# Two-layer graph attention on 4096 nodes: the flag from folded weights, x1 read back early, gathers in the values' buffer, plain stores

**Profiler page.** The page is one execution under the profiler, slowest core; times in us unless marked ns, Lnnn a source line. Parts: engine busy times, 40 slices in busy tenths (PEclk is TensorE's granted clock), DMA queues, the critical chain, the costliest instruction groups (busy, mean ns, idle before and its releaser), DMA issues.

```text
span 1725.3 us, 25036 instructions
## 1 busy us (share of the span) xinstructions
PE 1632.9 (95%) x7817; PEld 741.9 (43%) x7817; DVE 1189.5 (69%) x2509; ACT 425.0 (25%) x942; POOL 182.2 (11%) x197
## 2 busy tenths in 40 slices
PE   6899999999999999999999999999999999999932
PEld 3334444444444444444444444444444444444410
DVE  4988597766777777777777777777777777777422
ACT  2233322222222222222222222222222222222200
POOL 1333300000000000000000000000000000000161
PEclk9999999999999999999999999999999999999966
DMA  6455445555555555555555555555555555553569
GB/s 231 104 134 165 128 136 132 121 117 122 122 125 126 121 124 120 122 123 127 122 122 127 128 128 128 128 128 128 128 122 123 123 126 127 120 122 81 141 181 191
DMA packets 412032, 225.11 MB, mean 130 GB/s; under 512 B 345696, under 2 KB 345696, under 8 KB 411872
## 3 DMA queue, kind: packets, MB, share of 16 engines
q1 hardware_dynamic: 405216, 207.96, 50.4%
q0 software_dynamic: 6784, 16.78, 4.4%
HBM read 107.22 MB, written 33.56 MB: 82 GB/s over the span
## 4 chain that ended last, share of the span: by engine, by line
PE 85%; DVE 7%; issue 3%; POOL 2%; DMA 1%; ACT 0%; SPq 0%; POOLq 0%; DVEq 0%; ACTq 0%
PE bank L1005 84%; POOL ht L522 1%; DVE rows L697 1%; DVE h1t L709 1%; DVE ht L994 1%; DVE stats L686 1%; DVE rows L702 1%; DMA h1t<-h1s 1%; DVE ci L869 0%; DVE cm L866 0%; DVE rows L871 0%; POOL rstd L480 0%; PE bank L1018 0%; DVE wijf L759 0%; PE bank L1155 0%
## 5 line engine op out<-in xcount | busy, mean ns | idle before, releaser
L1005 PE MATMUL bank<-v,work 128*128 128x512 f16 x3072 | 693.9, 379 | 4.6 <-DMA work<-gmat 3.7
L1005 PE MATMUL bank<-ht,tb 128*128 128x512 f16 x3072 | 693.3, 379 | 0.0
L1005 PEld LDWEIGHTS bank<-v,work 128*128 128x128 f16 x3072 | 300.1, 98 | 367.6 <-DMA work<-gmat 5.9
L1005 PEld LDWEIGHTS bank<-ht,tb 128*128 128x128 f16 x3072 | 298.1, 98 | 355.6
L871 DVE SCALAR_TENSOR_TENSOR rows<-bank,r_all,rows 128x512 f32<-128x512 f32 x256 | 189.1, 739 | 205.7 <-PE bank L1005 205.7
L608 ACT ACTIVATE rows<-rows,shift 128x512 f32<-128x512 f32 x256 | 181.5, 709 | 415.7 <-DVE shift L879 415.7
L874 DVE TENSOR_REDUCE bmax<-rows 128x1 f32<-128x512 f32 x256 | 175.6, 686 | 8.9
L827 DVE SCALAR_TENSOR_TENSOR gmat<-rows,gmat 128x512 f16<-128x512 f32 x256 | 175.6, 686 | 5.8 <-ACT gmat L624 5.8
L866 DVE MAX8 cm<-rows 128x8 f32<-128x512 f32 x256 | 175.9, 687 | 0.2 <-DVE r_all L822 0.2
L869 DVE FIND_INDEX8 ci<-cm,rows 128x8 uint32<-128x512 f32 x256 | 175.2, 684 | 0.0
L624 ACT ACTIVATE gmat<-rows 128x512 f16<-128x512 f32 x256 | 154.8, 616 | 12.2 <-DMA work<-gmat 9.1
(11 more groups left out here) (96 smaller groups left out, 695.7 us busy)
## 6 DMA issues: line engine op xcount, KB each, us to landing
rows<-in_adj_dram SPq DMA_DIRECT2D x256, 256.0 KB, 3.1
rows<-in_x_dram SPq DMA_DIRECT2D x8, 1024.0 KB, 6.1
tt_scratch<-rows SPq DMA_DIRECT2D x8, 1024.0 KB, 5.0
tb<-tt_scratch SPq DMA_DIRECT2D x32, 256.0 KB, 2.7
xt<-in_x_dram SPq DMA_DIRECT2D x32, 256.0 KB, 3.0
out_dram<-x SPq DMA_DIRECT2D x32, 256.0 KB, 3.3
out_dram<-ht POOLq DMA_DIRECT2D x8, 1024.0 KB, 19.5
wh_scratch<-whs SPq DMA_DIRECT2D x31, 256.0 KB, 3.3
```

Of the source, the lines that this page charges most:

```text
L1005: ins = nc.tensor.matmul(dst, a, b, start=first and n == 0 and m == 0, stop=last and n == len(cs) - 1 and m == 2)
```

**Timings so far.**

| what | value |
|---|---|
| time, median of 3 runs | 1730.13 us (1729.29 to 1730.58) |
| span of the profiled execution | 1725.3 us |
| TensorE busy | 1632.9 us, 95% |
| VectorE busy | 1189.5 us, 69% |
| ScalarE busy | 425.0 us, 25% |
| GpSimd busy | 182.2 us, 11% |
| DMA over the whole span | 225.11 MB, 130 GB/s |
| TensorE's idle time before score and value products | 0.0 and 4.6 us |
| accumulating store of four tiles, issue to landing | 19.5 us |

**Computes.**

```python
# x: 4096 x 512, adj: 4096 x 4096, float32
h  = relu(layernorm(x))
a  = softmax((h @ Wq + bq) @ (h @ Wk + bk).T / sqrt(512) + 2 * adj)
x1 = x + a @ (h @ Wv + bv)
h1 = relu(layernorm(x1))
wh = (h1 @ weight).reshape(4096, 8, 64)
ai, aj = (wh * linear_i).sum(2), (wh * linear_j).sum(2)          # the logits
e  = leaky_relu(ai[:, None] + aj[None]) + ((1 - adj) * -1e10)[..., None]
out = x1 + einsum("ijh,jhf->ihf", softmax(e, axis=1), wh).reshape(4096, 512)
```

**Change tried.** The logits `ai`, `aj` are no longer computed tile by tile (twelve matmuls of 16 columns with `wij`, one copy). The flag's bound takes the largest entry of the folded weights `wijf` instead, times 512, so the reduction over partitions runs before the last but one step and the flag is set before the last. The buffers `ht` and `v` change their order so that their blocks come free one by one: x1 is read back from the output tensor into `ht`, a block behind each score block of the last tile, and the gathers go into `v`, behind the value products. VectorE adds x1 to the gathered tiles, 12 of them ahead of the branch and 20 between the fixes, and 16 plain stores of two tiles each replace the 8 accumulating ones of four. ScalarE's copy of `wh` in the last but one step stands at block 5, not 7. The general branch computes the logits itself.

```diff
-SPLIT_1, SPLIT_2 = 11, 23
+SPLIT = 7
+PRE = 12
-        ht = sb("ht", [P, 2, C, N], f16)
-        v = sb("v", [P, 2, NT, D], f16)
+        ht = sb("ht", [P, NB, 2, C, BW], f16)
+        v = sb("v", [P, NT, 2, D], f16)
-        gath = ht[:, :, :, :].rearrange("p a c n -> p (a c n)").bitcast(f32)\
-            .rearrange("p (t n) -> p t n", n=D)
+        x1_all = flat_ht.rearrange("p (t n) -> p t n", n=D)
+        gath = vraw.rearrange("p (t n) -> p t n", n=D)
...
 # SyncE
+            def load_x1(n, tiles):
+                sp.dma_start(x1_all[:, n * Q:n * Q + tiles],
+                             out_rows[n * Q:n * Q + tiles].rearrange("t p n -> p t n")).then_inc(x1_in[n], 16)
...
+                    if load_back and g >= 1:
+                        sp.wait_ge(qk_done, NB * tq.t + g)
+                        load_x1(g - 1, Q)
...
+                    if g == 0:
+                        sp.wait_ge(qk_done, NB * NT)
+                        sp.wait_ge(x1_out, 16 * (NT - 2))
+                        load_x1(NG - 1, Q - 2)
...
+                for n in range(NT // 2):
+                    sp.wait_ge(sum_ok, 2 * (n + 1))
+                    sp.dma_start(out_rows[2 * n:2 * n + 2].rearrange("t p n -> p t n"), gath[:, 2 * n:2 * n + 2])\
+                        .then_inc(out_out, 16)
 # GpSimd
             def gather(t0, t1):
                 for t in range(t0, t1):
+                    if t % Q == 0:
+                        pool.wait_ge(av_done, NB * (NT - 1) + t // Q + 1)
                     pool.indirect_dma_start(out=gath[:, t], out_offset=None, in_=wh_dram[:, :],
...
+            def reduce_over_rows():
+                pool.wait_ge(red_ok, 1)
+                nc.gpsimd.partition_all_reduce(redall[:, :], red[:, :], P, RMAX).then_inc(redall_ok, 1)
...
-                pool.wait_ge(qk_done, NB * NT)
-                gather(0, SPLIT_1)
-            main_phase(pool, step, (step_n,), (2,), between=first_gathers)
-            gather(SPLIT_1, SPLIT_2)
-            pool.wait_ge(red_ok, 1)
-            nc.gpsimd.partition_all_reduce(redall[:, :], red[:, :], P, RMAX).then_inc(redall_ok, 1)
-            gather(SPLIT_2, NT)
...
-                for g in range(NG):
-                    pool.wait_ge(sum_ok, Q * (g + 1))
-                    pool.dma_start(out_rows[g * Q:(g + 1) * Q].rearrange("t p n -> p t n"), gath[:, g * Q:(g + 1) * Q],
-                                   accum_op=ALU.add).then_inc(out_out, 16)
+                gather(0, SPLIT)
+            main_phase(pool, step, (step_n,), (2,), before=reduce_over_rows, between=first_gathers)
+            gather(SPLIT, NT)
 # ScalarE
-                    if tl is not None and g == (5 if tq is not None else NB - 1):
+                    if tl is not None and g == (5 if tq is not None or ta is not None else NB - 1):
 # VectorE
-                        nc.vector.tensor_scalar(aij[:, ds(tl.t, 1), :].rearrange("p a n -> p (a n)"),
-                                                aij_ps[:, 0:2 * H], 1.0 / W_UP, None, op0=ALU.mult).then_inc(aij_ok, 1)
...
+            def add_x1(t):
+                if t % Q == 0 or t == PRE:
+                    dve.wait_ge(gath_in[t // Q], 16 * Q)
+                    dve.wait_ge(x1_in[t // Q], 32 if t // Q == NG - 1 else 16)
+                if t == NT - 1:
+                    dve.wait_ge(x1_ok, NT)
+                nc.vector.tensor_tensor(gath[:, t], gath[:, t], x1[:, :] if t == NT - 1 else x1_all[:, t], ALU.add)\
+                    .then_inc(pre_ok, 1)
+            for t in range(PRE):
+                add_x1(t)
             dve.wait_ge(late_hi, 1)
             dve.wait_ge(wh_ok, NT)
             nc.vector.scalar_tensor_tensor(late[:, 1], wh_ps[:, :], LATE_UP / W_UP, late[:, 0],
                                            ALU.mult, ALU.subtract).then_inc(late_lo, 1)
...
                 for t in range(NT):
+                    if PRE + t < NT:
+                        add_x1(PRE + t)
                     dve.wait_ge(fix_mm, t + 1)
-                    if t % Q == 0:
-                        dve.wait_ge(gath_in[t // Q], 16 * Q)
+                    dve.wait_ge(pre_ok, t + 1)
                     nc.vector.scalar_tensor_tensor(gath[:, t], fix_ps[t % 4][:, :], 1.0 / LATE_UP, gath[:, t],
                                                    ALU.mult, ALU.add).then_inc(sum_ok, 1)
 # TensorE
-                        split_mm(aij_ps[:, 0:2 * H],
-                                 lambda c: ((h1t[:, 0, c], h1t[:, 1, c]), (wij[:, 0, c], wij[:, 1, c])),
-                                 range(C)).then_inc(wh_mm, 1)
```

More of the change, by code:

```diff
@@ L100, in build @@
         w1p = sb("w1p", [P, 2, C, D], f16)
-        wij = sb("wij", [P, 2, C, 2 * H], f16)
         xt = sb("xt", [P, 2, D], f32)
@@ L140, in build @@
         flag = sb("flag", [P, 1], i32)
[L143 to L146, removed]
+        vraw = v[:, :, :, :].rearrange("p b a c -> p (b a c)").bitcast(f32)
+        unit = [vraw[:, u * C * D:(u + 1) * C * D].rearrange("p (c n) -> p c n", c=C) for u in range(8)]
+        wt = vraw[:, 0:2 * C * D].rearrange("p (m c n) -> p m c n", m=2, c=C)
+        wraw = [unit[2], unit[5], unit[4], unit[6]]
+        bkb = unit[3][:, 0].rearrange("p (c n) -> p c n", c=C)
         linb = xt[:, :, :]
-        w1lin = [vraw[:, 7 * C * D:8 * C * D].rearrange("p (c n) -> p c n", c=C), wraw[:, 1]]
+        w1lin = [unit[7], unit[5]]
         wvp = work[:, :].rearrange("p (a c n) -> p a c n", a=2, c=C)
@@ L160, in build @@
         rtmp = h1t[:, :, :, :].rearrange("p a c n -> p (a c n)").bitcast(f32)
-        gath = ht[:, :, :, :].rearrange("p a c n -> p (a c n)").bitcast(f32)\
-            .rearrange("p (t n) -> p t n", n=D)
+        flat_ht = ht[:, :, :, :, :].rearrange("p g a c n -> p (g a c n)").bitcast(f32)
+        x1_all = flat_ht.rearrange("p (t n) -> p t n", n=D)
         late = h1s
@@ L165, in build @@
         one_hot = pre[:, N // 2:N].bitcast(f16)
-        wh_all = vraw.rearrange("p (t n) -> p t n", n=D)
+        gath = vraw.rearrange("p (t n) -> p t n", n=D)
+        wh_all = gath
         bank = [ctx.enter_context(nc.psum_tensor(f"bank{i}", [P, BW], f32)) for i in range(8)]
-        qk_ps, av_ps, wh_ps, aij_ps = bank[0:4], bank[4], bank[6], bank[7]
+        qk_ps, av_ps, wh_ps = bank[0:4], bank[4], bank[6]
         wt_ps, g_ps, fold_ps, v_ps, t_ps = bank[2:8], bank[2:6], bank[6], bank[0:4], bank[4:8]
         idxt_ps, fix_ps = bank[5], bank[0:4]
-        big = ht[:, :, :, :].rearrange("p a c n -> p (a c n)").bitcast(f32)
+        big = flat_ht
         ajb = [big[:, 0:N], big[:, N:2 * N]]
@@ L220, in build @@
         gath_in = [sem(f"gath{g}_in") for g in range(NG)]
-        out_out = sem("out_out")
+        x1_in = [sem(f"x1_{g}_in") for g in range(NG)]
+        pre_ok, out_out = sem("pre_ok"), sem("out_out")
+        gen_lin_in = sem("gen_lin_in")
         ajt_mm, ajt_ok, ajt_out = sem("ajt_mm"), sem("ajt_ok"), sem("ajt_out")
@@ L263, in load_w @@
             def load_w(m, w):
-                sp.dma_start(wraw[:, m], w.rearrange("(c p) n -> p c n", p=P)).then_inc(w_in[m], 16)
+                sp.dma_start(wraw[m], w.rearrange("(c p) n -> p c n", p=P)).then_inc(w_in[m], 16)
             def load_xg(g, par):
@@ L300, in transpose_h @@
                     sp.dma_start_transpose(
-                        ht[:, :, :, ds((Q * g + q) * P, P)].rearrange("p a c n -> p (a c) n"),
+                        ht[:, ds(g, 1), :, :, q * P:(q + 1) * P].rearrange("p b a c n -> p (b a c) n"),
                         hs[:, q].rearrange("p a n -> p (a n)")).then_inc(ht_in[q], 16)
@@ L365, in send_wh, with step @@
                 sp.dma_start(wh_rows[tl.t], whs[:, :]).then_inc(wh_out, 16)
-            def step(tq, ta, tl, load_adj=True, load_tt=True):
+            def load_x1(n, tiles):
+                sp.dma_start(x1_all[:, n * Q:n * Q + tiles],
+                             out_rows[n * Q:n * Q + tiles].rearrange("t p n -> p t n")).then_inc(x1_in[n], 16)
+            def step(tq, ta, tl, load_adj=True, load_tt=True, load_back=False):
                 for g in range(NB):
@@ L401, in last_product @@
                         sp.dma_start(idx_dram, idx16[:, :]).then_inc(idx16_out, 16)
+                sp.wait_ge(x1_out, 16 * (NT - 1))
+                sp.dma_start(x1_all[:, NT - 2], out_rows[NT - 2]).then_inc(x1_in[NG - 1], 16)
                 sp.wait_ge(idx16_out, 16)
@@ L417, in _ @@
             step(Tile(0, NT - 2), Tile(0, NT - 3), Tile(0, NT - 4), load_tt=False)
-            step(Tile(0, NT - 1), Tile(0, NT - 2), Tile(0, NT - 3), load_adj=False, load_tt=False)
+            step(Tile(0, NT - 1), Tile(0, NT - 2), Tile(0, NT - 3), load_adj=False, load_tt=False, load_back=True)
             last_product(Tile(0, NT - 1), Tile(0, NT - 2))
@@ L424, in _ @@
                     sp.wait_ge(gath_in[g], 16 * Q)
+                    sp.wait_ge(x1_in[g], 32 if g == NG - 1 else 16)
+                sp.wait_ge(pre_ok, PRE)
                 sp.wait_ge(wh_ok, NT)
@@ L428, in _ @@
```

(99 more changed lines are left out.)

4 lines of the change are left out of this document (removed).

**Forecast.** TensorE was taken to set the main phase's time, the tail deciding the rest. Terms -9.6 (matmuls) - 9 (earlier fixes) + 13 (adds) - 24 (drain) + 4 (reduction, read-back) = -26 us, so 1704 us, range 1694 to 1715.

**Effect.** The kernel now needs 2.2% less time.

| | before | after |
|---|---|---|
| time, median of 4 runs | 1729.71 us (1728.68 to 1730.58) | 1690.68 us (1688.80 to 1693.77) |
| span of the profiled execution | 1725.3 us | 1690.0 us |
| start of the first and of the last score matmul block shown in the traces | 215.6 and 1602.8 us | 207.4 and 1589.3 us |
| end of the last fix to end of the span | 30.7 us | 4.4 us |

The kernel is faster by 39.0 us: ratio 0.978, 95% interval 0.9767 to 0.9792. Cut at the first and the last score matmul, the two traces put the gain in three places. The prologue is 8.2 us shorter (215.6 to 207.4). The stretch between the first and last scores is 5.3 us shorter (1387.2 to 1381.9). What follows is 21.8 us shorter (122.5 to 100.7). That is 35.3 us between the profiled executions; the medians lie 3.7 us further apart.

A forecast was written before the change was run, and what follows sets the result against it.

The forecast's parts named there:

- The rest is decided behind the last tile: After the main phase's 9.6 us, all other gains and costs were placed in the tail behind the last tile.
- The logit matmuls, 9.6 us: Main phase: twelve logit matmuls per tile take 0.30 us of TensorE; without them 32 tiles give back 9.6 us in full.
- The gap ahead of the fixes, 9 us less: Tail: with the flag early, only the branch follows the late product, so fixes start near 1664, 9 us sooner.
- The reduction in the way, 2 us: Reduction with its 6 us idle comes ahead of the last but one tile's normalisation, for which TensorE waits: about 2 us cost.
- The read-back beside the transposes, 2 us: Last steps: 7 MB of x1 read back beside the transposes costs about 2 us.
- VectorE then paces the loop: Fix loop: 20 adds of x1 at an estimated 0.65 us each come between 28 fixes of 0.60 us: 13 us more.
- The drain, 24 us less: Behind the last fix: sixteen plain stores at 280 GB/s leave 5 to 8 us instead of 30.7 us, 24 us saved.
- The strongest way to slower: Read-back starves TensorE for two tiles (15 us), tail ends no sooner: near 1738 us; slower by over 0.2%: chance 0.03.

**Why the prediction was right about the way and wrong about the size.**

The forecast was 1704 us, 26 us less; the kernel gained 39. **Main cause of the measured outcome:** the largest single part of the gain is the final store. The stores accumulated into the output from GpSimd's queue. A kernel with the early flag and without the logit matmuls, but with the old buffers, gathers and accumulating stores, took 1705.0 us, and in it the stores kept the DMA engines busy without a gap for 45 us at 197 GB/s. With only the accumulation dropped there (x1 is then missing from the output) it took 1688.5 us, and with the stores also moved to SyncE, in halves and no longer behind the gathers, 1681.7. Adding x1 on VectorE, the read-back and later gathers take 9.0 us of this back, so that the kernel after stands at 1690.7. Beside these 14.3 us net, 9.4 to 11.5 come from the logit matmuls, 8.2 to 8.7 from the prologue and 4 to 6 from the early flag. The last figure is the flag's with the accumulating stores still there; its share may be another with plain ones.

- **What failed: the sum began at the main phase.** "The rest is decided behind the last tile" left out the prologue, which became 8.2 us shorter. The runs show GpSimd idle for 5.9 to 8.4 us between its reduction over partitions and its ordinary arithmetic, in both directions, as if the two needed different code. Before, the reduction was the last such work of an execution, and the next execution spent 11.17 us of idle ahead of its first iota, with TensorE's first transposes behind it. The change moves the reduction ahead of arithmetic that runs afterwards, so an execution ends with the kind of work that the next one begins with. Adding one unused multiply at the end of the kernel before took 8.7 us away (1729.3 to 1720.5); adding an unused reduction at the end of the kernel after cost 8.2 us (1690.7 to 1698.9). The trace of the kernel before had the sign, though none of the rows that I read did: 11.17 us of GpSimd idle at the start, ended by nothing that the profile shows, ahead of the first work of TensorE. I had priced the reduction's 6 us of idle, and did not ask where the way back was paid. With this term the forecast would have been 1696 us, and the measured time would have been within its range, moved with it (1686 to 1707 us).
- **The logit matmuls, 9.6 us:** right. Without them alone the profiled execution was 9.4 us shorter, and the median 11.5 us.
- **The gap ahead of the fixes, 9 us less:** too little; it closed whole, 13.6 us. The gap lay between the fixes' last operand (the low half of the last tile's `wh`) and the first fix matmul. I expected the branch to follow that operand still. With the flag set ahead of the last step TensorE had branched before its operand came: 0.06 us lie between operand and first fix.
- **The reduction in the way, 2 us:** the mechanism was right, the size too small. The normalisation of the last tile but one began 3.2 us after its input was ready (1599.4 to 1602.6), behind 7.31 us of GpSimd idle. VectorE and the transposes of the probabilities stood behind it, TensorE was idle for 3.66 us, and the next twelve products then ran at a granted clock of 0.50 and took 5.30 us instead of 2.75. From the first value product of that stretch to the last group of sixty it is 17.5 us, 3.8 more than before less its logit matmuls (13.7). In the four other kernels with the early reduction it was 16.2 to 18.4 us, three of them without a read-back; in the one that has only lost its logit matmuls it was 12.8. The sum had no term for the clock.
- **The read-back beside the transposes, 2 us:** nearly, at least 2.7. The transpose of `h1` in the step of the read-back landed in 7.1 us instead of 3.1, and TensorE was idle 2.7 us before the product that needs it. Between the first and the last scores 5.3 us are gained, where the logit matmuls of the 30 tiles in that stretch are 9.0; so 1.0 us more is lost there, and it is not located.
- **"VectorE then paces the loop", 13 us more:** nearly, 15 us. From VectorE's first fix to the end of its last it took about 35 us instead of 20. An add costs 0.60 us, but VectorE also waited 3.34 and 0.47 us for gathers. These start 8.4 us later behind the last score matmul than before (35.4 against 27.0 us), and the chain of waits runs through the whole row of 32 gathers, at 1.25 us each, before it reaches VectorE.
- **The drain, 24 us less:** right, with 26.3 us (30.7 to 4.4). The rate that I had put at 280 GB/s was 300 to 320 with the last gathers counted in.

Without the prologue the forecast of 26 us stands beside 30 to 31 us measured, and beside 27 us between the profiled executions. That it comes so near is in part luck: the gap and the drain gave 6.9 us more than forecast, the loop and the two costs took 4.5 us more. The strongest way to slower, transposes crowded out for two tiles, showed itself only as the waits above.

The Trainium skill, "GPSIMD Engine Reference", section "2.1 Instruction dispatch", says that GpSimd's kernels are loaded at run time and that the first call of a freshly loaded one costs about 6 us that no instruction in the profile shows. The traces agree on the way in: 5.9 to 7.2 us ahead of the reduction. Ahead of arithmetic behind a reduction they show 6.9 to 8.4 us inside an execution and 11.2 to 11.8 us at the start of one, which is more than the page's figure.

For accumulating DMAs the Trainium skill, "DMA: Bandwidth & Descriptors", section "Rules for kernel authors", says that the accumulate reads its destination and writes it later. The lower rate (197 against 334 GB/s on the same queue) agrees with engines that move each byte twice, but no run here separates that from another cost of the accumulation.

What stays open: the medians of before and after lie 3.7 us further apart than their profiled executions, of which 1.1 us is the profiled execution after being slower than its median; the rest is before's being quicker than its own runs, whose spans were 1726.1 to 1729.6 us where they are listed.

**What to carry to other kernels.**

Read the idle time at the very start of each engine as you read that of the tail: if GpSimd begins with a wait that nothing ends, look at which kind of work it did last, and let it finish with the kind that it begins with, under a drain that hides the switch. Where such a reduction moves ahead of other work, ask who waits for GpSimd's next instruction: here part of 7.3 us of its idle time reached TensorE as a wait, and then again as a lower clock. When data must be added to what lies in DRAM at the end of a kernel, compare the rate of the accumulating store with that of a plain one; reading back early and adding on an idle engine can be the cheaper way. A flag that is ready before the operand makes its branch free, but the gain reaches the end only if the stores are not behind something else in their queue.

**What the runs showed of the hardware.**

- What GpSimd did last in one execution still counts at the start of the next. Of the eight kernels profiled, the five in which arithmetic is the last of the two kinds of work had their first iota at 1.3 us; the three in which the reduction is the last (before, before without the logit matmuls, after with an unused reduction at the end) had it at 12.2, 12.7 and 12.8 us.
- Inside an execution GpSimd was idle 5.9 to 7.2 us ahead of a reduction over partitions and 6.9 to 8.4 us ahead of the arithmetic that followed one, wherever no longer wait covered it.
- Behind waits of 3.5 to 5.1 us TensorE's next twelve matmuls of 512 columns took 4.2 to 5.3 us instead of 2.75; in the kernel after the granted clock was 0.50 meanwhile, and 1.00 before the wait and again from 1616 us on.
- Stores of 8.4 MB from 128 partitions: accumulating from GpSimd 197 GB/s (counted once), plain from GpSimd 334, plain from SyncE in stores half as large 374, all at a DMA share near 1 and with some gathers in the windows.
